# Loading three type groups ahead of the last three bases, and moving the squares, scales and splits behind the first tile's end

### Which function is being tuned?

```python
def L0(h, bases, w_comp, h_bias, norm, src, dst, etype):
    weight = einsum('rb,bio->rio', w_comp, bases)
    h_rel = einsum('ni,rio->rno', h, weight)
    msg = h_rel[etype, src] * norm
    return segment_sum(msg, dst, num_segments=n_nodes) + h_bias

def L1(h, edge_index, W, b):
    row, col = edge_index with self loops
    dis = rsqrt(degree(row))
    h = h @ W.T + b
    return relu(segment_sum((dis[row] * dis[col])[:, None] * h[row], col))

h = maximum(layernorm(x), 0)
x = x + L0(h, bases, w_comp, h_bias, edge_weight1, src, dst, edge_type_32)
h = maximum(layernorm(x), 0)
x = x + L1(h, stack([src, dst]), W1, b1)
```

### What does the change do?

In SyncE's program the types of groups 3, 4 and 5 are issued right behind those of groups 1 and 2, ahead of bases 5, 6 and 7, of the two biases and of W1; before, they came behind all of these. In the list of steps the squares of bases 5 to 7 go from steps 0 to 2 to steps 12 to 14, the squares of W1 from step 3 to step 15, "largest" and "scale" from steps 7 and 8 to 16 and 17, and the eight base splits from steps 10 to 31 (three apart) to steps 18 to 36. Within a step the flush stands ahead of the squares.

```diff
-        SQ_SETUP, SC_AT, BS_AT, WT_AT = BEARLY, 7, 10, 38
+        SQ_SETUP, SC_AT, BS_AT, WT_AT = BEARLY, 16, 18, 38
...
         for n in range(NB):
-            STEPS[BS_AT + 3 * n].append(("bsplit", n))
+            STEPS[BS_AT + 18 * n // (NB - 1)].append(("bsplit", n))
         for n in range(SQ_SETUP, NB):
-            STEPS[n - SQ_SETUP].append(("sqb", n))
-        STEPS[NB - SQ_SETUP].append(("sqw", 0))
+            STEPS[LAST[0] + n - SQ_SETUP].append(("sqb", n))
+        STEPS[LAST[0] + NB - SQ_SETUP].append(("sqw", 0))
         STEPS[SC_AT].append(("largest", 0))
         STEPS[SC_AT + 1].append(("scale", 0))
...
-            for v in range(1, TRING):
+            for v in range(1, TRING + VEARLY):
                 load_types(v)
             for n in range(BEARLY, NB):
                 load_base(n)
...
             sp.wait_ge(s_xbase, 16 * NT)
-            for v in range(TRING, TRING + VEARLY):
-                load_types(v)
             load_x(0)
             load_x(1)
```

### Where does the old version spend its time?

One profiled execution on the slowest core, in us unless ns is written; L12 is line 12 of the kernel. 1 busy time (PEld: TensorE's weight loads), 2 busy tenths in 40 slices (PEclk: granted clock), 3 DMA queues, 4 the chain that ended last, 5 costly groups with the idle time before them and its releaser, 6 DMA issues.

```text
span 621.2 us, 15841 instructions
## 1 busy us (share of the span) xinstructions
PE 486.3 (78%) x5824; PEld 304.7 (49%) x5824; DVE 320.7 (52%) x929; ACT 152.0 (24%) x272; POOL 352.3 (57%) x473
## 2 busy tenths in 40 slices
PE   3031345487998999899999998989897676889996
PEld 1021335355554555666655665655554444545443
DVE  7898038885665337557456545545532221544121
ACT  3393225532222012222222203212210000341021
POOL 3333536886675776767767667677677777200000
PEclk9565656599999999999999999999998866889999
DMA  9896965557786886878868868688788778323042
GB/s 283 304 358 212 389 173 147 166 160 212 216 273 188 260 259 198 273 225 246 258 190 262 258 181 274 201 239 266 212 248 258 234 234 239 116 68 102 2 98 69
DMA packets 53427, 132.82 MB, mean 214 GB/s; under 512 B 12173, under 2 KB 18174, under 8 KB 53350
## 3 DMA queue, kind: packets, MB, share of 16 engines
q0 software_dynamic: 27040, 99.60, 53.5%
q1 hardware_dynamic: 25356, 30.99, 16.1%
q10 hardware_dynamic: 954, 1.13, 0.6%
HBM read 120.58 MB, written 11.10 MB: 212 GB/s over the span
## 4 chain that ended last, share of the span: by engine, by line
PE 50%; DMA 16%; DVE 11%; issue 7%; POOL 6%; ACT 5%; SPq 3%; ACTq 1%; DVEq 0%
PE PS L1520 22%; PE PS L1500 14%; DMA gath<-rows_layer,srcs 12%; PE PS L1594 7%; POOL gath L721 6%; PE PS L1540 4%; DMA types<-types_by_slot 2%; SPq L578 2%; ACT room_b L840 2%; DVE zt L1224 1%; DVE room_b L1224 1%; DMA edge_records<-room_c 1%; DVE room_b L1260 1%; DMA w1t<-edge_records,w1t 1%; PE PS L1506 1%
## 5 line engine op out<-in xcount | busy, mean ns | idle before, releaser
L721 POOL DMA_INDIRECT gath<-rows_layer,srcs x335 | 335.9, 1003 | 160.6 <-issue 84.9
L1500 PE MATMUL PS<-sel,gath 128*128 128x32 f16 (+8 forms) x4020 | 285.6, 202 | 59.9 <-DMA gath<-rows_layer,srcs 26.5
L1500 PEld LDWEIGHTS PS<-sel,gath 128*128 128x128 f16 x4020 | 223.2, 102 | 173.3 <-issue 95.8
L1520 PE MATMUL PS<-room_b,zt 128*128 128x512 f16 x480 | 165.5, 393 | 2.3 <-DVE sel L1146 1.4
L1520 PE MATMUL PS<-room_b 128*128 128x512 f16 (+1 forms) x480 | 150.1, 386 | 0.9 <-issue 0.7
L1140 DVE TENSOR_TENSOR masks<-iota_n,dloc 128x16 bf16<-128x16 f32 (+13 forms) x92 | 17.3, 188 | 91.6 <-issue 62.8
L1506 PE MATMUL PS<-oh_ad,gath 128*128 128x20 bf16 (+8 forms) x335 | 63.5, 190 | 0.0
L781 ACT CAST val<-val_f 128x64 f16<-128x64 f32 x42 | 11.0, 261 | 197.3 <-DVE val_f L1097 197.3
L1520 PEld LDWEIGHTS PS<-room_b 128*128 128x128 f16 (+1 forms) x480 | 47.6, 104 | 15.3 <-issue 2.6
L1520 PEld LDWEIGHTS PS<-room_b,zt 128*128 128x128 f16 x480 | 44.9, 99 | 9.5 <-issue 2.9
L1594 PE MATMUL PS<-zt,room_c 128*128 128x512 f16 (+1 forms) x160 | 36.2, 379 | 0.0
(11 more groups left out here) (202 smaller groups left out, 410.9 us busy)
## 6 DMA issues: line engine op xcount, KB each, us to landing
room_b<-in_L_gnn_bases_dram SPq DMA_DIRECT2D x8, 1024.0 KB, 9.3
gath<-rows_layer,srcs POOLq DMA_INDIRECT x335
types<-types_by_slot SPq DMA_DIRECT2D x168, 16.0 KB
x_t<-x_base SPq DMA_DIRECT2D x19, 128.0 KB
u_t<-in_x_dram SPq DMA_DIRECT2D x9, 256.0 KB, 5.7
x_base<-u_t SPq DMA_DIRECT2D x9, 256.0 KB
x_layer<-x_t SPq DMA_DIRECT2D x18, 128.0 KB
u_t<-x_layer SPq DMA_DIRECT2D x18, 128.0 KB, 2.7
```

The lines of the kernel that those rows point to most:

```text
L721: pool.indirect_dma_start(out=gath[:, s % UN, :], out_offset=None, in_=tab0_d[:, :], in_offset=bass.IndirectOffsetOnAxis(ap=srcs[:, s:s + ...
L1500: mm(there, gath[:, s % UN, D * t + P * f:D * t + P * (f + 1)], sel_parts[:, here, k, 0:NB * w, u], start=first and t == 0 and u == 1, sto ...
L1520: last = mm(PS[0:r, PBANK[q], :], zt[q % 2][:, t, f, b, 0:r], base_hl[:, b, u, f, :], start=(m == 0), stop=(m == NM - 1))
```

### How long did it take before?

| what | value |
|---|---|
| time, median of 3 runs | 622.98 us (622.06 to 623.92) |
| the profiled execution's own time | 623.06 us |
| its span in the profile | 621.2 us |
| TensorE matmul busy | 486.3 us (78%) |
| VectorE busy | 320.7 us (52%) |
| GpSimd busy | 352.3 us (57%) |
| ScalarE busy | 152.0 us (24%) |
| mean granted TensorE clock | 0.891 |

### What was expected?

The prediction took TensorE's stand at the slot loop's start, waiting for group 3's types, as the bound. It summed -13 + 6 ("largest") + 1 (splits) = -6 us, to 617 us, from 610 to 623.

### Did it help?

Change in run time: +0.53%.

The changed kernel takes 625.99 us (median of 14 runs, 623.76 to 628.52), the kernel before 622.91 us in the same series (14 runs, 620.14 to 625.03). The ratio is 1.0053, with a 95% interval from 1.0035 to 1.0071: slower by 0.5%. The profiled execution of the changed kernel took 626.14 us, its span is 624.3 us, and the mean granted clock is the same 0.891.

A forecast was written before the change was run, and what follows sets the result against it.

The forecast's parts named there:

- The 13 us taken away: Slot loop's start: TensorE's 12.99 us wait for group 3's one-hots goes; first tile ends near 79 instead of 92.
- W1 lands 6 us later, near 90 us: SyncE's loads: it waits for the ring of types ahead of base 5, so bases and W1 land some 6 us later.
- A wait of 6 us at "largest": Step 16: TensorE arrives near 89 and waits about 6 us for ScalarE's four squares, done from about 86 to 95.
- 1 us given back at the splits: Steps 18 to 36: eight splits on busy VectorE, the last one step ahead of the flush awaiting it, cost 1 us.
- Its own rival: Three more splits on full VectorE add 7 us, wait at "largest" 8 us, time 625 us; slower had chance 0.11.
- What is left moves the end: Behind the splits TensorE and the gathers go on in the same order, so the remaining -6 us moves the end.

### Why was the prediction wrong?

The prediction said that the change takes away 13 us at the loop's start and gives back 7 (6 at "largest", where all scales wait for the square of W1, and 1 at the splits), so that the kernel comes to 617 us. It came to 625.99 us against 622.91.

The names in short: ScalarE squares the bases and W1; at "largest" TensorE needs all these squares, at "scale" the common scale comes out of them, and only then ScalarE and VectorE can split the eight bases into two float16 parts each. At the end of a tile of slots both engines also flush its sums, and TensorE waits for that. Every engine goes through its list in order.

**The main cause.** The path at the loop's start does not run over group 3's types alone. It runs over W1's landing, the scales, the eight splits and the third tile's flush, and the change moved the scales to a later time by more than it shortened the rest. These rows of ScalarE are the first split and the third flush, first of the kernel before, then of the changed kernel:

```profile
91.17 2.00 ACT L840 ACTIVATE room_b<-room_b,scale_i 128x2048 f16<-128x2048 f32 x1 [4.86 <-DVE unscale_x L1254]
...
135.37 2.07 ACT L829 ACTIVATE room_b<-PS 128x512 f16<-128x512 f32 x4 [2.42 <-DVE room_b L1260]
```

```profile
101.97 3.90 ACT L838 ACTIVATE room_b<-room_b,scale_i 128x2048 f16<-128x2048 f32 x2 [4.80 <-DVE unscale_x L1252]
...
137.62 2.06 ACT L827 ACTIVATE room_b<-PS 128x512 f16<-128x512 f32 x4 [3.77 <-DVE room_b L1258]
```

The first split begins 10.8 us later than before, and the third flush 35.65 us behind it in place of 44.20. So 8.55 us were won there (by the lists of steps, eight fewer slots and no first flush lie between), and 2.25 us are lost in all. The interval of 35.6 us stayed within 0.1 us in three more kernels with the same steps, whose scales came between 96.5 and 108.6 us, and that of 44.2 us in one more with the old steps.

Another 0.8 us is lost between the third flush and the end of slot 38. There the granted clock is 0.50 (1.2 GHz) behind TensorE's stand of 5.07 us, and two products of a base together take 1.05 us; in the kernel before it is 1.00 (2.4 GHz) behind a stand of 1.40 us at most, and they take 0.59. First the window of the kernel before, then that of the changed kernel:

```profile
136.00:140.00 4.00, 3.52 (x26) 1.44 (x26) 3.97 (x11) 1.43 (x3) 3.09 (x4) 1.00 0.59 164
```

```profile
139.00:143.00 4.00, 3.84 (x20) 1.92 (x21) 3.33 (x9) 1.50 (x4) 2.70 (x3) 0.50 0.76 205
```

That makes 3.06 us at slot 38, and the medians differ by 3.08. Two runs show that both parts lie on the path: without W1's square the scales came at 96.5 us and the kernel took 618.97 us; with the low parts of the splits as zeros (0.91 us in place of 2.35) the third flush came 27.39 us behind the scales and the kernel took 615.80 us.

**Where the forecast lost its 9 us.** The forecast had TensorE 13 us early at the first tile's end, 7 us early behind "largest" and 6 us early behind the splits. The traces have it 13.23 us early at the end of slot 12, 16.82 at slot 16 and 5.25 at slot 17 (behind "largest"), and 3.06 us late at slot 38. So of the miss of 9.1 us only 1.8 arose up to "largest", although the wait there was much longer than forecast, and 7.3 us arose at the splits and the flushes behind it.

**The 13 us taken away: right.** The wait at group 3's look is gone, and the first tile ends at 78.70 us, where 79 was forecast. (That wait stood behind slot 6, the seventh slot, and not behind slot 7 as the prediction says; nothing hangs on it.) The gain at slot 16 is 16.8 us even, since the first flush no longer waits behind a split (1.70 us in place of 5.36).

**W1 lands 6 us later, near 90 us: wrong, and the first step that failed.** Its square began at 95.17 us in place of 83.81, 11.4 us later. The forecast counted only SyncE's wait for the ring of types. Bases 5 to 7 are issued from 60.3 instead of 54.4 us, as thought; but with the order of loads alone, where that wait is there too, W1's square began at 87.33 us, 3.5 us later than before. The rest came from the gain itself: with TensorE no longer standing at slot 7 the gathers ran on, nine more of them went out by 86.64 us, and on DMA engines that were full (share 1.05, 379 GB/s) their 2.7 MB are 7 us, an estimate that fits the 7.8 us between the two squares. The Trainium skill's "DMA: Bandwidth & Descriptors", section "Issuing engines are not separate DMA queues", says that DMAs issued from different engines run on the same 16 DMA engines and interleave; the traces agree, with W1's landing 16.8 us behind its issue without these gathers and 26.2 us with them. The gathers are not all of it: with W1 and the bases issued earlier and the gathers running, W1 landed at 89.7 us.

**A wait of 6 us at "largest": too short at both ends.** TensorE stood 11.00 us. It came there at 86.3 us, where 89 was forecast, which only moves 2.7 us from the gain ahead into the wait; and it left at 97.3 us in place of 95, which is the 2.3 us that W1 cost beyond the forecast. The forecast had seen ScalarE's queue of squares and had its end at 95 us, which is when W1's square only began. Without W1's square the wait was still 3.93 us, because ScalarE squares three bases behind the first flush until 91.1 us; the rest of the 11.00 us hangs on W1. Had W1 come as forecast, with TensorE away at 95, the third flush would have begun near 135.3 us by the interval of 35.65 us, as in the kernel before (135.37): an estimate, but by it W1's landing by itself would not have saved the forecast.

**1 us given back at the splits: wrong, and the step that failed by most.** Between the ends of slots 17 and 38 the kernel before took 36.31 us and the changed one 44.62, 8.3 us more in place of 1. Before, one split lies ahead of the first flush, four lie between the first and the second and three between the second and the third, and TensorE is held for 5.4, 5.5 and 0.2 us at the three flushes. After, three lie ahead of the second flush, close behind the late scales, and five between the second and the third, and it is held for 1.7, 10.9 and 5.1 us. At the second flush ScalarE comes 7.4 us after slot 24's end (3.8 us before):

```profile
104.01 4.62 DVE L1258 SCALAR_TENSOR_TENSOR room_b<-room_b,scale_i 128x2048 f16<-128x2048 f32 x2 [1.75 <-ACT room_b L838]
109.27 0.35 DVE L1091 TENSOR_REDUCE val_f<-PS 128x64 f32<-128x192 f32 x1
...
109.91 0.26 ACT L779 CAST val<-val_f 128x64 f16<-128x64 f32 x1 [4.05 <-DVE val_f L1095]
110.06 2.00 ACT L838 ACTIVATE room_b<-room_b,scale_i 128x2048 f16<-128x2048 f32 x1
...
111.97 2.04 ACT L827 ACTIVATE zt<-PS 128x512 f16<-128x512 f32 x4
...
115.39 0.78 PE L1498 MATMUL PS<-sel,gath 128*128 128x72 f16 x6 [10.86 <-DVE zt L1222]
```

VectorE's two splits (4.62 us) stand ahead of a look's values, ScalarE waits 4.05 us for these values, then does one more split, and only then flushes; slot 24 had ended at 104.53. At the third flush, at 137.62 us, the last split on VectorE is the releaser:

```profile
135.24 2.34 DVE L1258 SCALAR_TENSOR_TENSOR room_b<-room_b,scale_i 128x2048 f16<-128x2048 f32 x1
```

The prediction had both facts, that VectorE was full there (14.27 us of 17) and that the last split stood one step ahead of the flush that waits for it, and yet priced them at 1 us in the sum. Its own rival put three more splits on a full VectorE at 7 us and the wait at "largest" at 8 us, and came to 625 us. That is nearly what happened, with 8.3 us in place of the 7, though between the second and the third flush it was two more splits, and the other part of the 8.3 us arose at the second flush. With the splits two steps apart the kernel took 623.49 us and the wait at the third flush fell from 5.1 to 2.1 us, so the spacing alone was some 2 us of this (the intervals of the two ratios overlap). That the rest is the amount of VectorE's work behind the scales is argued from the run with zeros as low parts, which won 8.8 us.

**What is left moves the end: about right.** Slot 38 was 3.06 us late and the median 3.08 us; with the new steps alone 9.1 and 8.9, with the order of loads alone 4.4 and 5.0, and in the other four variants the shift at slot 38 and that of the span of the same profile differ by 2.2 us at most.

**What stays open.** In the profile of the changed kernel slots 98 to 102 lose another 3.2 us, in a stretch with a lower granted clock, first that of the kernel before, then of the changed kernel:

```profile
222.00:228.00 6.00, 5.47 (x66) 3.17 (x65) 1.48 (x5) 0.00 (x0) 4.77 (x5) 1.00 0.79 250
```

```profile
228.00:234.00 6.00, 5.60 (x42) 2.84 (x43) 1.00 (x3) 0.00 (x0) 4.29 (x5) 0.72 0.82 244
```

Five of the six variants lose 0.5 us or less at these slots and the sixth 0.95; part of the 3.2 us comes back by slot 334 (4.89 us late) and at the end (span 3.1 us longer). It looks like an event of that run rather than a part of the cause, but that is not shown. How much of W1's 11.4 us the biases ahead of it make was not tried by itself. Neither leaving out W1's square nor writing the low parts as zeros was tried on the kernel before, so how much each would win there is not known.

### What carries over to other kernels?

When a stand is taken away, ask which milestone ended next in the old trace (here W1's square, within 1 us of the types that TensorE waited for) and follow the whole chain from it to the next place where the main engine needs a result, over every engine that works its list in order. Ask also what the gain lets run on: here nine more gathers went to full DMA engines, and the load that everything then waited for came later by about their 7 us. Price each engine's work between two waits as a sum of its rows: the eight splits, at 2.35 us each on VectorE, were priced at 1 us and cost 8.3. And if two traces are at hand, look for an interval between two milestones that stays constant (35.6 and 44.2 us here): it parts "the start came late" from "the stretch got longer" at once.

### What did the runs show of the hardware?

- The same 1 MB load of W1 landed 16.8 us behind its issue with the gathers held from 73.35 us on, and 26.2 us with them running. Both contain what was queued ahead of it: in the kernel before, issued at 59.44 us close behind the bases and with the gathers held from 73.4 us on, it took 24.3 us. In two profiles with the same loads and steps up to that point its square began at 92.48 and 95.17 us, so such a landing moves by some 3 us from run to run.
- SyncE's issue rows were longer while the DMA engines were full: in the kernel before four type loads of 16 KB took 1.7 us to issue ahead of the bases, and 12 took 15.0 us behind them. The rows include waits for the ring of types, so this is no pure price of an issue, and the cause is not shown.
- Behind a stand of 5.07 us TensorE went on at a granted clock of 0.50 (1.2 GHz) for the window of 139 to 143 us; in the kernel before, where it stood 1.40 us at most around the same flush, it was 1.00 (2.4 GHz) from 136 to 140 us.
- Writing 2048 float16 zeros for each partition on VectorE took 0.91 us as 1024 uint32 elements. The Trainium skill's "VectorE: DVE Perf Modes", section "Zero memsets can be issued as uint32 (trn2)", says that a zero memset of 2-byte elements can be issued at 4 bytes for each element and so takes half the elements; the trace shows that form.
